# The last layer norm of a routed attention kernel, moved into the iterations of its last head

### Which function is being tuned?

```python
q, k = x @ q_w[h].T, x @ k_w[h].T                       # 8 heads of 128
v = sum_e gate_v[..., h, e] * (x @ v_w[h, e])           # 8 experts
ctx = softmax(q @ k.T * SCALE) @ v
out = sum_h sum_e (ctx * gate_o[..., h, e]) @ o_w[h, e]
x = layernorm(x + out)      # (x - mean) / sqrt(var + 1e-5), over the 256 columns
```

### What was edited?

The norm of a batch becomes `norm(batch)` on each engine inside `routed_heads`. The iterations of the last head are laid out apart, so that some of them call it: VectorE takes batch b - 2 in iteration b (from 2 on), GpSimd and ScalarE take batch b - 3 (from 3 on), SyncE stores it, and `last_outputs` takes the rest. Buffers of the norm hold one batch in place of eight. The block `last_norm` is gone.

```diff
-        def heads(eng, body, last_outputs):
-
-
-            with eng.Fori(0, FH // 2) as hh:
+        def heads(eng, body, last_outputs, begin={}, inside={}):
+
+
+            def head(parity, h, first):
+                body(parity, 1 - parity, h, 0, B - 1, first)
+                with eng.Fori(1, B) as b:
+                    body(parity, parity, h, b, b - 1, first + b)
+
+            with eng.Fori(0, FH // 2 - 1) as hh:
                 for parity in range(2):
-                    h = hh * 2 + parity
-                    first = hh * (2 * B) + parity * B
-                    body(parity, 1 - parity, h, 0, B - 1, first)
-                    with eng.Fori(1, B) as b:
-                        body(parity, parity, h, b, b - 1, first + b)
+                    head(parity, hh * 2 + parity, hh * (2 * B) + parity * B)
+            head(0, FH - 2, (FH - 2) * B)
+            first = (FH - 1) * B
+            body(1, 0, FH - 1, 0, B - 1, first)
+            body(1, 1, FH - 1, 1, 0, first + 1)
+            body(1, 1, FH - 1, 2, 1, first + 2, **begin)
+            with eng.Fori(3, B) as b:
+                body(1, 1, FH - 1, b, b - 1, first + b, **{k: (lambda f=f, b=b: f(b)) for k, f in inside.items()})
...
+            def next_x(h, b):
+                sp.wait_ge(chunk_ps, h * (B * CHUNKS) + b * CHUNKS + value_chunk(NT - 1, VCH - 1) + 1)
+                sp.dma_start(xhl[:].rearrange("p a k t -> p (a k t)").bitcast(F32),
+                             dram["xs"][bass.ds((b + 1) % B, 1)].rearrange("o p n -> p (o n)")).then_inc(x_loaded, 16)
+
+            def store(batch):
+                sp.wait_ge(out_ready, batch + 2)
+                dst = dram["out"][batch] if isinstance(batch, int) else dram["out"][bass.ds(batch, 1)].rearrange("o n d -> (o n) d")
+                sp.dma_start(dst.rearrange("(t p) d -> p t d", p=P), batch_of(acc, batch)).then_inc(out_stored, 16)
+
+            with sp.Fori(0, FH - 1) as h:
 
                 sp.wait_ge(w_split, h * B + 1)
-                sp.dma_start(stage[:], dram["wf"][bass.ds((h + 1) % FH, 1)].rearrange("o p n -> p (o n)")).then_inc(w_loaded, 16)
+                sp.dma_start(stage[:], dram["wf"][bass.ds(h + 1, 1)].rearrange("o p n -> p (o n)")).then_inc(w_loaded, 16)
                 with sp.Fori(0, B) as b:
-
-                    sp.wait_ge(chunk_ps, h * (B * CHUNKS) + b * CHUNKS + value_chunk(NT - 1, VCH - 1) + 1)
-                    sp.dma_start(xhl[:].rearrange("p a k t -> p (a k t)").bitcast(F32),
-                                 dram["xs"][bass.ds((b + 1) % B, 1)].rearrange("o p n -> p (o n)")).then_inc(x_loaded, 16)
+                    next_x(h, b)
+            sp.wait_ge(w_split, (FH - 1) * B + 1)
+            sp.dma_start(stage[:], dram["wf"][0]).then_inc(w_loaded, 16)
+            with sp.Fori(0, 3) as b:
+                next_x(FH - 1, b)
+            with sp.Fori(3, B) as b:
+                next_x(FH - 1, b)
+                store(b - 3)
+            store(B - 3)
+            store(B - 2)
+            store(B - 1)
             sp.wait_ge(x_loaded, 16 * (FH * B + 1))
             sp.wait_ge(w_loaded, 16 * (FH + 1))
+            sp.wait_ge(out_stored, 16 * B)
...
+            g.memset(mhalf[:], -0.5).then_inc(norm_const, 1)
+            g.memset(eps[:], LN_EPS).then_inc(norm_const, 1)
+            g.memset(zero[:], 0.0).then_inc(norm_const, 1)
+            pool.wait_ge(norm_const, 3)
+            pool.sem_inc(rstd_ready, 1)
+            pool.sem_inc(out_ready, 1)
+            pool.sem_inc(var_ready, 1)
             pool.wait_ge(acc_loaded, 16 * B)
+
+            def norm(batch):
+                pool.wait_ge(var_ready, batch + 2)
+                pool.wait_ge(out_ready, batch + 1)
+                g.tensor_tensor(out=ve[:], in0=mv[:, :, 1], in1=eps[:], op=ALU.add).then_inc(norm_step, 1)
+                pool.wait_ge(norm_step, batch * 3 + 1)
+                g.tensor_tensor(out=rstd[:], in0=ve[:], in1=mhalf[:], op=ALU.pow).then_inc(norm_step, 1)
+                pool.wait_ge(norm_step, batch * 3 + 2)
+                g.tensor_tensor(out=shift[:], in0=mv[:, :, 0], in1=rstd[:], op=ALU.mult).then_inc(norm_step, 1)
+                pool.wait_ge(norm_step, batch * 3 + 3)
+                g.tensor_tensor(out=shift[:], in0=zero[:], in1=shift[:], op=ALU.subtract).then_inc(rstd_ready, 1)
...
-            def iteration(parity, before, h, b, previous, i):
+            def iteration(parity, before, h, b, previous, i, early=None):
+                if early is not None:
+                    early()
...
-            heads(pool, iteration, lambda i: outputs(B - 1, i, last=True))
+            def last_outputs(i):
+                norm(B - 3)
+                outputs(B - 1, i, last=True)
+                norm(B - 2)
+                norm(B - 1)
+
+            heads(pool, iteration, last_outputs, inside={"early": lambda b: norm(b - 3)})
...
                 exp(1)
+                if middle is not None:
+                    middle()
                 value_hi(2)
...
+            def norm(batch):
+                act.wait_ge(rstd_ready, batch + 2)
+                for t in range(NT):
+                    tile = batch_of(acc, batch)[:, t, :]
+                    last = a.activation(tile, tile, ACT.Identity, bias=shift[:, t:t + 1], scale=rstd[:, t:t + 1])
+                last.then_inc(out_ready, 1)
+
             def last_outputs(i):
                 for t in range(NT):
                     outputs(t, i, last=True)
-
-            heads(act, iteration, last_outputs)
+                    if t == 0:
+                        norm(B - 3)
+                norm(B - 2)
+                norm(B - 1)
+
+            heads(act, iteration, last_outputs, inside={"middle": lambda b: norm(b - 3)})
...
                 outputs(2, i)
+                if middle is not None:
+                    middle()
                 value_lo(3)
...
+            def norm(batch):
+                dve.wait_ge(added, ((FH - 1) * B + 2 + batch + 1) * (NT * ADDS))
+                dve.wait_ge(var_ready, batch + 1)
+                for t in range(NT):
+                    last = v.bn_stats(out=stats[:, t, :], in_=batch_of(acc, batch)[:, t, :])
+                last.then_inc(stats_ready, 1)
+                dve.wait_ge(rstd_ready, batch + 1)
+                dve.wait_ge(stats_ready, batch + 1)
+                v.memset(pad[:], 0.0)
+                for t in range(NT):
+                    last = v.bn_aggr(out=mv[:, t, :], in_=stats[:, t, :])
+                last.then_inc(var_ready, 1)
+
             def last_outputs(i):
                 for t in range(NT):
                     outputs(t, i, last=True)
-
-            heads(dve, iteration, last_outputs)
+                norm(B - 2)
+                norm(B - 1)
+
+            heads(dve, iteration, last_outputs, begin={"middle": lambda: norm(0)}, inside={"middle": lambda b: norm(b - 2)})
...
-def last_norm(nc, dram, kept):
...
-            last_norm(nc, dram, kept)
```

More of the change, by code:

```diff
@@ L1184, in routed_heads @@
         ident = sb("identB", [P, P])
+        stats = sb("statsC", [P, NT, 6])
+        mv = sb("mvC", [P, NT, 2])
+        ve = sb("veC", [P, NT])
+        rstd = sb("rstdC", [P, NT])
+        shift = sb("shiftC", [P, NT])
+        mhalf = sb("mhalfC", [P, NT])
+        eps = sb("epsC", [P, NT])
+        zero = sb("zeroC", [P, NT])
+        pad = sb("padC", [P, 1])
         ps = ctx.enter_context(nc.psum_tensor("psB", [P, 8, BANK], F32))
@@ L1230, in routed_heads @@
         dve_step = sem("dve_stepB")
+        stats_ready = sem("stats_readyC")
+        var_ready = sem("var_readyC")
+        norm_const = sem("norm_constC")
+        norm_step = sem("norm_stepC")
+        rstd_ready = sem("rstd_readyC")
+        out_ready = sem("out_readyC")
+        out_stored = sem("out_storedC")
         DVE_STEPS = 2
@@ L1264, in chunk_of, with b_is_first, batch_of @@
             return what[0] == "v", int(what[1]), c - before(what, VCH, OCH)
-        def heads(eng, body, last_outputs):
-            with eng.Fori(0, FH // 2) as hh:
-                for parity in range(2):
-                    h = hh * 2 + parity
-                    first = hh * (2 * B) + parity * B
-                    body(parity, 1 - parity, h, 0, B - 1, first)
-                    with eng.Fori(1, B) as b:
-                        body(parity, parity, h, b, b - 1, first + b)
+        def heads(eng, body, last_outputs, begin={}, inside={}):
[4 more added lines that the diff above has]
+            with eng.Fori(0, FH // 2 - 1) as hh:
+                for parity in range(2):
+                    head(parity, hh * 2 + parity, hh * (2 * B) + parity * B)
[6 more added lines that the diff above has]
+                body(1, 1, FH - 1, b, b - 1, first + b, **{k: (lambda f=f, b=b: f(b)) for k, f in inside.items()})
             last_outputs(FH * B)
+        def b_is_first(b):
+            return isinstance(b, int) and b == 0
+        def batch_of(tile, batch):
```

(27 more changed lines are left out.)

### What does the profiler show before the change?

How to read it: one execution, slowest core, us unless ns; L and a number is a source line. 1 busy time by engine, 2 the same in 40 slices (tenths; PEclk the granted TensorE clock), 3 DMA queues, 4 the chain that set the end, 5 groups by cost and what they waited for, 6 DMA issues and landing times. The chain is left out here.

```text
span 3296.2 us, 58442 instructions
## 1 busy us (share of the span) xinstructions
PE 3023.1 (92%) x15506; PEld 2343.6 (71%) x15506; DVE 2473.9 (75%) x6556; ACT 1582.6 (48%) x3806; POOL 1490.5 (45%) x2128
## 2 busy tenths in 40 slices
PE   5988989988876479999999999999999999999995
PEld 3555665656543268888888888888888888888884
DVE  4565676676553378888888888888888888888886
ACT  1456666667655234444444444444444444444444
POOL 0223343433332235555545545555555555555556
PEclk9999999999977589999999999999999999999998
DMA  3222212212100040111010110111010101011101
GB/s 96 87 70 70 69 54 80 78 54 68 45 23 23 26 174 25 38 55 38 25 67 26 38 56 37 38 54 38 25 63 29 38 25 67 25 38 54 38 36 66
DMA packets 61581, 169.71 MB, mean 51 GB/s; under 512 B 12432, under 2 KB 26128, under 8 KB 50704
## 3 DMA queue, kind: packets, MB, share of 16 engines
q1 hardware_dynamic: 61456, 168.28, 14.5%
HBM read 132.06 MB, written 35.65 MB: 51 GB/s over the span
## 5 line engine op out<-in xcount | busy, mean ns | idle before, releaser
L1553 PE MATMUL psB<-whl,cT 128*128 128x512 f32 x3120 | 777.0, 397 | 7.7 <-DVE vacc L1435 6.5
L1553 PE MATMUL psB<-whl,xhlB 128*128 128x512 f32 x3072 | 745.8, 392 | 0.3
L1553 PEld LDWEIGHTS psB<-whl,cT 128*128 128x128 f32 x3120 | 579.5, 188 | 146.2 <-DVE vacc L1435 10.3
L1553 PEld LDWEIGHTS psB<-whl,xhlB 128*128 128x128 f32 x3072 | 577.8, 188 | 128.4 <-DVE part L1431 1.7
L1363 ACT ACTIVATE weighted<-psB,go 128x256 f32<-128x256 f32 x1040 | 431.0, 470 | 384.7 <-PE psB L1553 379.4
L1317 POOL TENSOR_TENSOR total<-weighted 128x256 f32<-128x256 f32 x260 | 191.6, 737 | 854.5 <-ACT weighted L1363 820.4
L1435 DVE SCALAR_TENSOR_TENSOR vacc<-psB,gs,vacc 128x128 f32<-128x128 f32 x1536 | 435.5, 343 | 41.4 <-PE psB L1553 40.9
L723 DVE TENSOR_REDUCE nmx<-psA 128x1 f32<-128x128 f32 (+3 forms) x512 | 246.3, 485 | 286.7 <-PE psA L960 283.0
L1317 POOL TENSOR_TENSOR total<-total,weighted 128x256 f32<-128x256 f32 x520 | 400.8, 771 | 76.3 <-ACT weighted L1363 45.1
L1373 ACT ACTIVATE vhl<-vsum 128x128 fp32r<-128x128 f32 x256 | 79.6, 311 | 464.0 <-DVE vsum L1470 464.0
L548 ACT ACTIVATE pT<-psA 128x384 f32<-128x384 f32 (+1 forms) x384 | 199.7, 522 | 165.0 <-PE psA L983 135.0
(11 more groups left out here) (188 smaller groups left out, 5052.6 us busy)
## 6 DMA issues: line engine op xcount, KB each, us to landing
xhlB<-routed_input SPq DMA_DIRECT2D x65, 1024.0 KB, 4.8
stage<-in_wf SPq DMA_DIRECT2D x8, 2304.0 KB, 9.2
split_heads<-raw SPq DMA_DIRECT2D x32, 512.0 KB, 2.8
q<-split_heads SPq DMA_DIRECT2D x192, 64.0 KB, 2.2
k<-split_heads SPq DMA_DIRECT2D x192, 64.0 KB, 2.3
routed_input<-xhl SPq DMA_DIRECT2D x8, 1024.0 KB, 3.9
x_in<-in_x SPq DMA_DIRECT2D x8, 512.0 KB, 4.0
x<-in_x SPq DMA_DIRECT2D x8, 512.0 KB, 4.6
```

Of the source, the lines that this page charges most:

```text
L1553: last = mm(out, stationary(s), moving(m), start=(k == 0), stop=(k == n - 1))
```

### How fast was the old version?

| | |
|---|---|
| time, median of three runs | 3295.21 us (3288.07 to 3296.4) |
| the profiled execution's own time | 3297.91 us |
| its span | 3296.2 us |
| mean granted clock of TensorE | 0.958 |
| busy: PE, DVE, ACT, POOL | 3023.1, 2473.9, 1582.6, 1490.5 us |
| L1328, the adds into `acc` by POOL | 260 operations, 191.9 us |

### Did it help?

About level: a run takes 0.44% less time than it did.

The changed kernel takes 3280.87 us (median of seven runs, 3278.7 to 3282.36) against 3294.45 us of the kernel before (seven runs). The ratio is 0.9956, with a 95% interval of 0.9946 to 0.9966: 0.44% faster, 11 to 18 us.

A forecast was written before the change was run, and what follows sets the result against it. PE sets the pace in the last head, busy for all 318 us, with a serial tail of 23.4 us behind it. From 3295.2 us, minus 11 for the tail, plus 3 in the iterations, gives 3287 us, range 3279 to 3294.

The forecast's parts named there:

- The main cause, the shorter tail: Behind GpSimd's last residual add: two of eight batches remain, so the 23.4 us serial tail falls by about 11 us.
- The work inside the iterations: Six last-head iterations: 2.2 us more DVE work makes low halves miss PE's need by 0.7 us; 0.5 us each, 3 in all.
- The norm of batch 5 ahead of the last adds: On GpSimd, before its last residual adds: this norm now stands ahead of them and costs about 0.7 us.
- The rival: Last head: inserted DVE and ScalarE work delays PE in full, 23 us against 11 won, 3307 us; slower by over 0.3%: 0.09.

### Why was the prediction right, and what it left out?

The forecast was 3287 us (3279 to 3294), as a tail 11 us shorter against 3 us lost in the iterations. The time is 3280.87 us, inside the range, but the gain was 14 us where the sum said 8. The larger chance, 0.54, stood on a change within 0.3%; what came, 0.44% faster, had 0.37. The main cause is the one that the forecast named: the tail behind GpSimd's last add into the residual fell from 23.38 to 11.41 us. That is 12.0 us, by far the largest part of the gain.

**The main cause, the shorter tail: right.** The forecast read the tail before as a serial row (last add, statistics, root, 32 ScalarE operations, store) of 23.4 us, and put 11.4 us in its place, two batches one behind the other: twice GpSimd's root and twice ScalarE's four operations, 2.0 us each, and 3.4 us for the store. It lists the statistics too, but leaves them out of the sum. That fits the trace, where VectorE's statistics of the last batch (3266.23 to 3267.63) run beside GpSimd's root of the batch before. The tail came out at 11.41 us. With the old separate block kept but cut to the last two batches, and the loops as before, the tail was 11.57 us: the six batches that left it are worth 12 us, whatever becomes of the loops.

**The work inside the iterations: the mechanism was right, the size was not.** TensorE reads each operand as a high and a low half, and VectorE makes the low halves of the probabilities by a subtraction that now stands behind the inserted statistics. The forecast had TensorE, which needs them halfway through the context product, miss them by 0.7 us: 0.5 us net in each of six iterations, 3 us in all. It missed them by about 0.12, and with the inner norms taken out the changed kernel was only 0.6 us shorter from the first load of the last head to the last add. The mis-sized term is the delay on VectorE. The forecast had 2.2 us, the durations of the operations with a memset and waits on top; the inserted operations took 1.83 us on VectorE from the first of them to the next old operation, 0.2 us of that was made up right behind them, and the subtraction of the low halves moved by 1.63 us. The room was 1.5 us, so 0.6 us too much in the delay made the loss about five times too large. With four more statistics operations (1.32 us) the loss rose to 1.1 us per iteration over the changed kernel's: beyond the room nearly all is paid.

**The norm of batch 5 ahead of the last adds: 0.7 us forecast, 0.1 measured.** From the last load of x to the last add it is 30.54 us, against 30.43 before. From that norm GpSimd goes straight on to its first add of the last batch, 1.11 us behind the start of the two ScalarE products that the add reads. In the kernel before, with no norm ahead of it, the add came 0.92 us behind that start: GpSimd would have waited for ScalarE nearly as long anyway.

**The rival (all inserted work stands in TensorE's path, 23 us): wrong.** The iterations and the stretch behind them grew by 0.8 us. ScalarE's 2.07 us per batch went into idle time: its wait for VectorE at that place was 2.19 us before and is 0.22 now.

**What the forecast left out is the loop.** It costed the norm and gave the laying out of the heads no term. But the outer loop, two heads long, runs one time fewer, and each jump back of it costs 3.1 to 4.6 us: VectorE stands for 3.1 and 2.0 us before its first two operations behind the jump, and TensorE idles 2.1 us for it, once all four PSUM banks are full of products that VectorE has yet to read. With the new layout alone, and no norm moved, the kernel was 4.6 us faster (ratio 0.9986, 0.9976 to 0.9995); with every head written out, and no norm moved, it was 11.5 us faster (0.9965, 0.9952 to 0.9978). The Trainium skill, "Runtime: NRT & Kernel Launch", section "Instruction fetch mechanics", says that straight code is fetched ahead and mostly hidden, while a taken branch to a target outside the engine's small window stalls for a fetch. The traces agree: the two gaps stand once behind each outer jump (three, two or none in a trace), and seven steps into new code without a jump showed none. That the stall is a fetch is the page's reading; the profile says only that the engine waited for nothing it records.

Together: 12.0 for the tail and 3.4 for the jump (means of the traces), less 0.8 by which the last head's iterations and the stretch behind them grew, is 14.6 us. The ratio of 0.9956 stands for 14.5 us, with 11 to 18 in its interval; that the two agree so closely is luck, as the jump's share alone is uncertain by more than a microsecond. Against the forecast's 8 us, the jump adds 3.4, the smaller loss in the iterations 2.3 and the tail with the norm of batch 5 ahead of it 0.9: all three went the same way, so no error hid another, and the range held because it was 15 us wide. The two profiled executions are further apart, 18.6 us, since 5.5 us of that lie in the untouched first sublayers. A second trace of the kernel before had 5 us less there as well.

### What carries over to other kernels?

Work behind the last matmul costs its full length; the same work inside a loop that TensorE paces costs only what passes the next deadline. Find that deadline (which operation asks, and when, against when its input is ready) rather than the idle share of the engine, and measure how far the input really moves. Read a diff for what it does to loops too: here a change of the norm also took away one jump back of a long outer loop, for a quarter of the gain, and writing out all the heads in the kernel before, which touches no arithmetic, gave 11.5 us, nearly as much as the whole change. The two together were not run.

### What did the runs show of the hardware?

Behind a jump back of the long outer loop VectorE stands for 3.0 to 3.4 us ahead of its first operation and for 2.0 to 2.3 us more ahead of its second, at all 17 such jumps in the traces. TensorE, behind them, idles 2.0 to 2.5 us. The inner loop jumps back too, but shows no such gap: its iterations take 32.3 us, like the one that has no jump ahead of it. The Trainium skill, "Advanced Engine Details and Errata", section "Control Flow Timing", has an unconditional branch at about 51 ns; the gap of 3.1 us at the outer jump is sixty times that, so it isn't the branch itself. What else it could be than the fetch, such as the loop's own bookkeeping, was not tried by a run.

The jump costs more when TensorE's clock falls behind it. In the kernel before, the step that took 35.61 us shows the granted clock like this (windows view: the stretch and its length, busy us and instructions of PE, PEld, DVE, ACT and POOL, the granted clock, the DMA share and GB/s):

```profile
2735.00:2740.00 5.00, 2.91 (x13) 2.08 (x12) 2.83 (x9) 0.84 (x2) 0.72 (x1) 1.00 0.01 3
2740.00:2745.00 5.00, 4.94 (x14) 3.20 (x14) 3.15 (x10) 1.04 (x3) 2.06 (x3) 0.66 0.00 0
```

TensorE is busy for 2.91 of 5 us at the full 2.4 GHz, and then the clock is down to 1.2 GHz for part of the next 5 us, which gives the mean of 0.66. In a second trace of the same kernel the same jump took 34.27 us, with the clock at 1.00 throughout:

```profile
2732.80:2737.80 5.00, 2.96 (x13) 2.14 (x12) 2.86 (x9) 0.84 (x2) 0.72 (x1) 1.00 0.01 3
2737.80:2742.80 5.00, 4.79 (x20) 3.30 (x20) 4.55 (x14) 1.04 (x3) 2.30 (x4) 1.00 0.00 0
```

So it is at all 17 jumps. Seven left the clock at 1.00 behind TensorE's gap, and their steps took 34.27 to 34.75 us. Ten were followed by 5 us with a mean clock of 0.66 to 0.70, and their steps took 35.24 to 35.78 us, about 1 us more. TensorE's gap was 2.04 to 2.45 us in the first group and 2.04 to 2.46 us in the second, so its length does not tell them apart; what does, no run shows.
